# One summed product per group of four states: ScalarE scales GpSimd's k, GpSimd adds all four

**Profiler page.** The page is one execution under the profiler, slowest core; times in us unless marked ns, Lnnn a source line. Parts: engine busy times, 40 slices in busy tenths (PEclk is TensorE's granted clock), DMA queues, the critical chain, the costliest instruction groups (busy, mean ns, idle before and its releaser), DMA issues.

```text
span 742.7 us, 12238 instructions
## 1 busy us (share of the span) xinstructions
PE 635.0 (85%) x3704; PEld 472.8 (64%) x3704; DVE 583.5 (79%) x998; ACT 383.3 (52%) x702; POOL 463.2 (62%) x284
## 2 busy tenths in 40 slices
PE   3679988999699869987998799869987798798994
PEld 1257656676467656765666567656765576487994
DVE  5088799779777988797878798888779899777663
ACT  2645665286237724662566355735484341285662
POOL 1274449764894489448944894579466966155553
PEclk9869999999899989999999899999999999999998
DMA  4320132032302130223023301330042032325330
GB/s 163 126 117 0 69 118 72 0 116 72 100 0 116 72 100 0 105 81 99 0 74 112 100 0 47 139 99 0 2 169 77 24 143 93 121 80 144 95 100 15
DMA packets 24941, 58.69 MB, mean 79 GB/s; under 512 B 3118, under 2 KB 17458, under 8 KB 20800
## 3 DMA queue, kind: packets, MB, share of 16 engines
q1 hardware_dynamic: 21376, 50.40, 20.3%
q0 software_dynamic: 3088, 7.39, 2.8%
q10 hardware_dynamic: 432, 0.40, 0.2%
HBM read 49.47 MB, written 9.22 MB: 79 GB/s over the span
## 4 chain that ended last, share of the span: by engine, by line
PE 52%; DVE 15%; issue 12%; POOL 7%; ACT 7%; DMA 4%; DVEq 1%; SPq 1%; POOLq 0%; ACTq 0%
PE dv L539 19%; PE ysum L555 11%; PE bank L416 8%; DVE dv L987 4%; DVE prod L1006 4%; POOL big L1354 2%; PE bank L452 2%; PE bank L437 2%; PE bank L426 2%; PE bank L444 2%; PE ysum L668 2%; PE dv L654 2%; POOL rows_d L1394 2%; POOL prod L1375 2%; DVE k_pool L987 2%
## 5 line engine op out<-in xcount | busy, mean ns | idle before, releaser
L539 PEld LDWEIGHTS dv<-big,xcT 128*128 128x128 f32 x2048 | 264.8, 200 | 124.8 <-DVE prod L1006 70.2
L539 PE MATMUL dv<-big,xcT 128*128 128x129 f32 (+1 forms) x2048 | 284.4, 289 | 54.8 <-DVE prod L1006 54.7
L987 DVE TENSOR_TENSOR_SCAN dv<-dv,a_bar 128x512 f32<-128x512 f32 x192 | 232.5, 1219 | 36.5 <-PE dv L539 27.8
L812 ACT ACTIVATE a_bar<-dt,neg_a 128x512 f32<-128x512 f32 x256 | 168.3, 713 | 107.3 <-DVE dv L987 57.3
L1006 DVE SCALAR_TENSOR_TENSOR prod<-dv,inv_a,big 128x512 f32<-128x512 f32 x192 | 139.4, 726 | 16.1 <-POOL prod L1375 16.1
L1364 POOL TENSOR_TENSOR prod<-k_pool,big 128x1024 f32<-128x1024 f32 x32 | 75.5, 2358 | 103.3 <-DVE k_pool L987 103.3
L1354 POOL TENSOR_TENSOR big<-pack,bc_T 128x2064 f32<-128x2064 f32 x32 | 119.4, 3737 | 24.5 <-DVE bc_T L951 24.4
L1375 POOL TENSOR_TENSOR prod<-prod 128x1024 f32<-128x1024 f32 x31 | 73.1, 2359 | 35.3 <-DVE prod L1006 35.0
L987 DVE TENSOR_TENSOR_SCAN k_pool<-dv,a_bar 128x512 f32<-128x512 f32 x64 | 77.7, 1214 | 4.9 <-PE dv L539 4.9
L1369 POOL TENSOR_TENSOR prod<-prod 128x1024 f32<-128x1024 f32 x31 | 73.1, 2359 | 0.0
L555 PE MATMUL ysum<-prod,diag 128*128 128x512 f32 x128 | 68.5, 662 | 0.0
(11 more groups left out here) (177 smaller groups left out, 796.1 us busy)
## 6 DMA issues: line engine op xcount, KB each, us to landing
big<-c_scratch SPq DMA_DIRECT2D x32, 1024.0 KB, 5.6
big<-experts_d SPq DMA_DIRECT2D x8, 578.0 KB, 4.3
x_in<-x_d SPq DMA_DIRECT2D x8, 256.0 KB, 5.0
x_res<-x_d SPq DMA_DIRECT2D x8, 256.0 KB, 6.2
xcT<-rows_d SPq DMA_DIRECT2D x15, 129.0 KB, 2.1
skip<-rows_d SPq DMA_DIRECT2D x15, 129.0 KB, 2.2
gate_z<-rows_d SPq DMA_DIRECT2D x10, 129.0 KB, 2.1
rows_d<-pad POOLq DMA_DIRECT2D x1, 1032.0 KB, 10.9
```

Source lines behind the costliest of these rows:

```text
L539: last = nc.tensor.matmul(to[:, j * P:j * P + w], xcT[p][:, j, h * P:(h + 1) * P], delta[:, s, j, 0:w], start=(j == 0), stop=(j == TILES - 1),
L812: nc.scalar.activation(a_bar[(2 * s + h) % RING][:, :], dt[p][:, h, :], ACT.Exp, scale=neg_a[:, at:at + 1]).then_inc(abar_ready, 1)
L987: nc.vector.tensor_tensor_scan(to, dv[h][s % 2][:, :], a_bar[(2 * s + h) % RING][:, :], 0.0, ALU.add, ALU.mult).then_inc(scanned, 1)
```

**Old kernel.**

| | us |
|---|---|
| median of 3 runs | 742.12 (740.94 to 742.91) |
| the profiled execution, its own time | 744.54 |
| its span in the profile | 742.7 |
| TensorE matmul busy in it (PE) | 635.0 (85%) |
| VectorE (DVE) | 583.5 (79%) |
| GpSimd (POOL) | 463.2 (62%) |
| ScalarE (ACT) | 383.3 (52%) |
| from one subtraction for `y` to the next (starts 281.45 and 357.05) | 75.60 |

**Reference program.**

```python
# x: (8, 512, 128) float32; first a selective state-space layer, then a mixture of 8 experts
x_conv = silu(depthwise_conv4(x_in) + conv_b)            # x_in, z = split(layernorm(x) @ in_proj_w.T + in_proj_b)
dt_low, Bm, Cm = split(x_conv @ x_proj_w.T)              # 64, 16, 16
dt = softplus(dt_low @ dt_proj_w.T + dt_proj_b)
A = -exp(A_log).T                                        # 256 channels x 16 states
def step(h, inp):
    xt, dtt, Bt, Ct = inp
    A_bar = exp(dtt[..., None] * A)
    B_bar = (A_bar - 1.0) / safe_A * Bt[:, None, :]
    h = A_bar * h + B_bar * xt[..., None]
    y = einsum('bds,bs->bd', h, Ct) + D * xt
    return (h, y)
x = x + (scan(step) * silu(z)) @ out_proj_w.T + out_proj_b
# experts: the top one of 8 by layernorm(x) @ Wr + br
x = x + gate * (gelu(xn @ W1[e] + b1[e]) @ W2[e] + b2[e])
```

**Modification.** GpSimd's product enters the same sum as the other three: ScalarE multiplies `k_pool` in place by 1/A, GpSimd multiplies it by C and makes three additions per group (first, pool, last), and TensorE adds one sum per group and half with the identity. The matmuls with `diag` and their setup go; for the last group of the last batch TensorE adds the four products singly. The copy `bc_T` moves from state 10 to 11, the building of `delta` from states (1, 5, 11, 15) to (1, 5, 9, 12), where the second quarter is now built in its own batch, and the scatter of batch b-1 from state 15 to states 4 and 6 of the next batch, two tiles each. The loop over pairs of batches is written out on all five engines.

```diff
-GROUPS, TERMS = S // 4, 2
+GROUPS, TERMS = S // 4, 1
...
-        diag = sb("diag", [P, H, GROUPS, P])
...
-            with sp.Fori(0, (NB - 2) // 2) as i:
+            for i in range((NB - 2) // 2):
...
-            def add_term(n, g, term, tail=False):
-                if term == 0:
-                    pe.wait_ge(prod_pool, NP_ * n + g + 1)
-                elif tail:
-                    pe.wait_ge(prod_vec, H * NV * n + vec_halves(4 * g + 4))
-                else:
-                    pe.wait_ge(trio_added, GROUPS * n + g + 1)
-                if g == 0 and term == 0 and not early(n):
+            def add_group(n, g, h):
+
+                pe.wait_ge(quad_added, GROUPS * n + g + 1)
+                if g == 0 and h == 0 and not early(n):
                     pe.wait_ge(y_ready, n)
-                for h in range(H):
-                    weights = ident if term == 1 else diag[:, h, g, :]
-                    nc.tensor.matmul(ysum[:, h, :], weights, prod[(2, 3)[term]][:, h, :],
-                                     start=(g == 0 and term == 0), stop=(g == GROUPS - 1 and term == 1),
-                                     skip_group_check=True).then_inc(summed, 1)
+                nc.tensor.matmul(ysum[:, h, :], ident, prod[3][:, h, :], start=(g == 0), stop=(g == GROUPS - 1),
+                                 skip_group_check=True).then_inc(summed, 1)
 
             def body(b, p, first=False, last=False):
...
-                    if s >= 4 and s % 4 in (1, 2):
-                        add_term(b, s // 4 - 1, s % 4 - 1)
-                    elif s in (1, 2) and not first:
-                        add_term(b - 1, GROUPS - 1, s - 1)
+                    if s % 4 in (1, 2) and (s >= 4 or not first):
+                        add_group(*((b, s // 4 - 1) if s >= 4 else (b - 1, GROUPS - 1)), s % 4 - 1)
...
+            def scale_pool(n, s):
+
+                for h in range(H):
+                    act.wait_ge(scanned, 32 * n + 2 * s + h + 1)
+                    at = h * S + s
+                    nc.scalar.activation(k_pool[:, h, :], k_pool[:, h, :], ACT.Identity,
+                                         scale=inv_a[:, at:at + 1]).then_inc(pool_scaled, 1)
+
...
+                    if s % 4 == 3:
+                        scale_pool(b, s - 1)
...
-                            dve.wait_ge(summed, SUMS * n + 2 * TERMS * g)
+                            dve.wait_ge(summed, SUMS * n + H * TERMS * g)
...
-                    if n is not None and s == 10:
+                    if n is not None and s == 11:
                         copy_bcT(n)
...
             def times_c(n, s):
-                pool.wait_ge(scanned, 32 * n + 2 * s + 2)
+                pool.wait_ge(pool_scaled, H * NP_ * n + H * pool_before(s + 1))
                 pool.wait_ge(c_loaded[s // 4], 16 * (n + 1))
                 if not (early(n) and s < 4):
-                    pool.wait_ge(summed, SUMS * n + 2 * TERMS * (s // 4) - 2)
+                    pool.wait_ge(quad_added, GROUPS * n + s // 4)
                 nc.gpsimd.tensor_tensor(prod[2][:, :, :], k_pool[:, :, :],
                                         c_all[:, s:s + 1, :].to_broadcast([P, H, L]), ALU.mult).then_inc(prod_pool, 1)
 
-            def add_pair(n, g):
+            def add_first(n, g):
                 pool.wait_ge(prod_vec, H * NV * n + vec_halves(4 * g + 2))
                 nc.gpsimd.tensor_tensor(prod[1][:, :, :], prod[0][:, :, :], prod[1][:, :, :],
                                         ALU.add).then_inc(pair_added, 1)
 
-            def add_third(n, g):
+            def add_pool(n, g):
+                pool.wait_ge(pair_added, GROUPS * n + g + 1)
+                pool.wait_ge(prod_pool, NP_ * n + g + 1)
+                nc.gpsimd.tensor_tensor(prod[2][:, :, :], prod[1][:, :, :], prod[2][:, :, :],
+                                        ALU.add).then_inc(trio_added, 1)
+
+            def add_last(n, g):
+                pool.wait_ge(trio_added, GROUPS * n + g + 1)
                 pool.wait_ge(prod_vec, H * NV * n + vec_halves(4 * g + 4))
-                pool.wait_ge(pair_added, GROUPS * n + g + 1)
-                nc.gpsimd.tensor_tensor(prod[3][:, :, :], prod[1][:, :, :], prod[3][:, :, :],
-                                        ALU.add).then_inc(trio_added, 1)
+                nc.gpsimd.tensor_tensor(prod[3][:, :, :], prod[2][:, :, :], prod[3][:, :, :],
+                                        ALU.add).then_inc(quad_added, 1)
 
             def times_gate(t, p):
                 pool.wait_ge(y_ready, t + 1)
@@ -1386,11 +1389,11 @@
...
-            def scatter(t):
+            def scatter(t, tiles=range(TILES)):
                 pool.wait_ge(placed, 9 * t + 8)
                 pool.wait_ge(xn2_ready, t + 1)
                 pool.sem_inc(wait_carrier)
-                for j in range(TILES):
+                for j in tiles:
                     nc.gpsimd.indirect_dma_start(rows_d, bass.IndirectOffsetOnAxis(ap=slot_i[:, j:j + 1], axis=0),
                                                  row[:, j, :], None, bounds_check=ROWS - 1,
                                                  oob_is_err=False).then_inc(scattered, 16)
@@ -1400,31 +1403,31 @@
                 t = None if first else b - 1
                 for s in range(S):
                     if s % 4 == 0 and s > 0:
-                        add_third(b, s // 4 - 1)
+                        add_last(b, s // 4 - 1)
                     elif s == 0 and t is not None:
-                        add_third(b - 1, GROUPS - 1)
+                        add_last(b - 1, GROUPS - 1)
+                    if s % 4 == 3 and not (last and s == S - 1):
+                        add_first(b, s // 4)
                     if s % 4 == 3:
                         times_c(b, s - 1)
                     if s % 4 == 3 and not (last and s == S - 1):
-                        add_pair(b, s // 4)
+                        add_pool(b, s // 4)
                     if n is not None and s == 1:
                         rstd(n)
-                    if t is not None and s == 1:
-                        build_delta(b, 2)
+                    if t is not None and s in (1, 5, 9):
+                        build_delta(b, 1 + s // 4)
                     if t is not None and s == 3:
                         residual_bias(t)
                     if t is not None and s == 4:
                         times_gate(t, 1 - p)
-                    if t is not None and s == 5:
-                        build_delta(b, 3)
+                    if t is not None and t > 0 and s in (4, 6):
+                        scatter(t - 1, (s - 4, s - 3))
                     if t is not None and s == (8 if last else 9):
                         rstd_2(t)
-                    if n is not None and s == 11:
+                    if n is not None and s == 12:
                         build_delta(n, 0)
-                    if t is not None and s == (12 if last else 15):
+                    if last and s == 12:
                         scatter(t)
-                    if n is not None and s == 15:
-                        build_delta(n, 1)
 
             nc.gpsimd.memset(pad[:, :], 0.0).then_inc(pad_zero, 1)
             pool.wait_ge(pad_zero, 1)
@@ -1439,7 +1442,7 @@
             for g in range(4):
                 build_delta(0, g)
             body(0, 0, first=True)
-            with pool.Fori(0, (NB - 2) // 2) as i:
+            for i in range((NB - 2) // 2):
                 body(2 * i + 1, 1)
                 body(2 * i + 2, 0)
```

More of the change, by code:

```diff
@@ L272, in program @@
             sem("delta_ready"), sem("dv_ready"), sem("abar_ready"), sem("scanned"))
-        prod_vec, prod_pool, pair_added, trio_added, summed = (
-            sem("prod_vec"), sem("prod_pool"), sem("pair_added"), sem("trio_added"), sem("summed"))
+        prod_vec, prod_pool, pool_scaled, summed = (
+            sem("prod_vec"), sem("prod_pool"), sem("pool_scaled"), sem("summed"))
+        pair_added, trio_added, quad_added = sem("pair_added"), sem("trio_added"), sem("quad_added")
         y_ready, yg_ready, out_done, res_ready = sem("y_ready"), sem("yg_ready"), sem("out_done"), sem("res_ready")
@@ L630, in _ @@
             body(0, 0, first=True)
-            with pe.Fori(0, (NB - 2) // 2) as i:
+            for i in range((NB - 2) // 2):
                 body(2 * i + 1, 1)
@@ L687, in tiles @@
                             ranks(NB - 1)
-            for i in range(2):
-                pe.wait_ge(prod_vec, H * NV * (NB - 1) + vec_halves(S - 4 + i + 1))
+            for i in range(4):
+                if i == 2:
+                    turn_row(0, 0)
+                    turn_row(0, 1)
+                    pe.wait_ge(prod_pool, NP_ * NB)
+                else:
+                    pe.wait_ge(prod_vec, H * NV * (NB - 1) + vec_halves(S - 4 + i + 1))
                 for h in range(H):
-                    nc.tensor.matmul(ysum[:, h, :], ident, prod[i][:, h, :], start=False, stop=False,
```

(7 more changed lines are left out.)

**Effect.** Slower: a run takes 9.1% more time than it did.

| | before | after |
|---|---|---|
| median, us | 742.51 (4 runs) | 811.79 (4 runs, 808.27 to 820.94) |
| ratio, 95% interval | | 1.0913 (1.0867 to 1.0958) |
| from one subtraction for `y` to the next | 75.60 | 85.30 (starts 400.90 and 486.20) |

The change makes the kernel 9% slower. The 811.79 us include one slow execution, 820.94 us (span 819.1), which is also the profiled one; the ratio is taken without it, from four others with a median of 811.0 us.

A forecast was written before the change was run, and what follows sets the result against it. TensorE was taken to set the pace inside a batch, with three engines level afterwards. About 6.9 (matmuls) + 3 (schedule) - 4.9 (late scaling) = 5 us per batch, 35 us over seven batch distances, gave 707 us, between 685 and 732.

The forecast's parts named there:

- The schedule: At the batch's end: scatter no longer before GpSimd's delta gives back about 3 us per batch; constants also replace loop registers.
- The late scaling: ScalarE's order, state 6 behind the gate, perhaps state 10 behind the softplus: GpSimd's product about 10 us late; 4 to 5 us per batch charged.
- VectorE's wait for one buffer: After the late product, three additions follow one another and VectorE waits for buffer 1; within the 4 to 5 us charge.
- My strongest way to the other side: GpSimd, late and nearly full, holds VectorE 6 us or more at each late group: about 756 us; chance of slower 0.12.
- Eight matmul pairs' time on the chain: TensorE, each batch: removing the eight matmuls with diag, four pairs nearly all on the chain, gains 6.9 us.
- three engines level at 61 to 63 us per batch: Busy time per batch after the change: about 61 TensorE, 62 GpSimd, 63 VectorE, with ScalarE at 46.

**Why the prediction was wrong.**

**The main cause.** The scaling of GpSimd's k stands in ScalarE's in-order program behind work that isn't ready when k is: at state 6 behind the gate's silu passes, whose input TensorE delivers late, at state 10 behind normalise2, a copy and the softplus's first part. It runs 11.4 and 10.7 us after the scan. With only these two calls moved forward, every instruction kept, the kernel took 750.29 us, not 811.79; the kernel before takes 742.5.

**The schedule: right in size.** I expected 3 us per batch from re-timing scatter and delta, and something from writing out the batches. Alone these took the kernel from 742.65 to 726.45 us, 2.3 us for each of seven batch distances. Which of them gave it, and so whether my reason (the scatter no longer ahead of the delta) is the right one, no run shows.

**The late scaling: mechanism right, size wrong.** I saw from the trace of before that the product would be some 10 us late at state 6 and perhaps at state 10, and charged 4.9 us per batch. The two late places cost 61.5 / 7 = 8.8 us (33.4 us in all when state 6's call was moved alone, 28.1 more when state 10's followed), and the scaling in the better order still 17.5 / 7 = 2.5 us against a kernel that leaves it out (732.74 us), together 11.3. I took it that VectorE's wait for one buffer would be all. In the trace the delay passes round a ring: GpSimd's additions are late, VectorE and TensorE wait for them (3.4 and 5.8 us at the first place), TensorE's in-order program then has dt's projection late, the softplus starts late, and the next scaling stands behind the softplus. In each of the seven batches that prepare a next one, the two scalings run 10.0 to 11.5 and 9.7 to 14.0 us after their scans.

But the first delay doesn't make the second: with state 6's call moved alone, state 10's scaling still ran 10.3 us after its scan. Nor is the lateness itself the price: at state 6 GpSimd was busy with its own work for most of the 11.4 us and waited 2.8 for ScalarE, at state 10 9.7. And a part of state 10's cost lies outside the ring: with its scaling late, VectorE's pass that ends the softplus (`dt`) runs beside GpSimd's delta and addition and takes 2.91 us; with both calls moved, as in the kernel before, it takes 1.22. How much of the 28.1 us this is, no run separates. My strongest way to the other side, VectorE held at the two late groups, had the place and direction right, but at 14 us over before (756) it was too short by 56.

**Eight matmul pairs' time on the chain: worth nothing.** This step, 6.9 us of TensorE per batch taken as gained because they lay on the chain, failed outright, and it is the largest part of the miss. With the new sum and no scaling at all the kernel took 732.74 us against 726.45 with the old sum in the same schedule: 0.9 us per batch distance lost where 6.9 were to be gained. The trace of that kernel shows two things in place of the gain. GpSimd, busy 374.6 of 443.6 us in six batches, has at group 1 four scatter issues and a delta behind the gate and then product and additions without a gap, and TensorE's sum now waits for the last of them: the chain left TensorE (`dv` from 34.2% to 7.6% of it) and went to GpSimd. And TensorE's granted clock over six batches fell from 0.95 to 0.91, so that 54.8 us of matmuls left and its busy time fell by 19.3, from 67.3 to 64.1 us per batch and not to the 61 that I expected. I had set three engines level at 61 to 63 us per batch and not asked which one of them would have its work bunched in one group. How much of this the waits took and how much the clock, no run separates.

**The sum again, by runs.** Per batch distance: schedule -2.3, new sum +0.9, scaling +2.5, its place in ScalarE's program +8.8, together +9.9, or 69 us for seven, where -5 was forecast. Of the 14.9 us between, 7.8 are the matmuls (-6.9 forecast, +0.9 measured), 6.4 the scaling and its place (4.9 and 11.3) and 0.7 the schedule (-3 and -2.3). The terms are differences of whole kernels, and a term might be other in another order.

**Not the main cause.** GpSimd's third addition isn't it: all three are in the kernel of 732.74 us. There, though, the one addition more lengthens the chain at group 1 by 2.4 us, and how much of the new sum's missing gain that is no run separates. Nor is the loss a matter of the place at which TensorE takes the sum: a state later gave 805.09 us, and 58.9 us of waiting turned up at VectorE. With the third addition taken out and the late scaling left, but GpSimd's first addition behind its product, it was 835.65 us, with VectorE waiting 116 us: an independent operation queued behind a late one is late too. ScalarE shows the same in the changed kernel: it stood idle 3.28 us until the gate's second pass at 420.32, though k had been complete since 412.1. The Trainium skill, "Perfetto Trace Analysis", Tensor Engine Instruction (MATMUL, LD_WEIGHTS), calls ScalarE, VectorE and GpSimd strict FIFO; this trace agrees.

**What to carry to other kernels.**

When a step is moved to an engine with time to spare, look at what stands before it in that engine's program at the moment its input is ready; that ScalarE was busy only 52% of the time said nothing here, and two calls moved were worth 61.5 us of 812. Then look at what the next engine is doing at that moment: it was busy itself for most of one delay and waited out nearly all of the other. If the step lies in a loop between engines, don't charge one wait: follow the delay until it meets the same engine again. And before counting removed matmuls as gain, see which engine has the bunched work that becomes the chain next.

**What the runs showed of the hardware.**

With less work and more short waits TensorE was slower for each matmul. With its `diag` matmuls gone and idle time in their place (15.8 us before `dv` became 32.5, and 0 before `ysum` 15.0) the granted clock of six batches was 0.91 against 0.95, and a `ysum` record took 725 ns on the mean against 593 for the same records with the old sum. In the changed kernel, after 5.8 us without a matmul, a pair of them took 2.08 us at a granted clock of 0.50, and the next pair, 7 us later, 1.02 us. GpSimd's additions mostly kept their 2.35 us (second addition 2359 ns on the mean before and 2351 after). Once in each of seven batches, though, a delta and the first addition behind it took 4.65 and 3.34 us, where the others take 3.67 and 2.36, so the first addition's mean is 2580 ns. Each time both overlap VectorE's `dt` pass, which reads two SBUF tensors of 128x1024 and takes 2.91 us there; in the kernel before GpSimd stood idle during it (from 324.2 to 333.6 in the batch of 75.6 us), and it took 1.22. With both scalings moved forward an addition that starts 0.16 us after that pass took 3.28 us, while the pass kept its 1.21. The slowing stands only where the two overlap; no run varied the overlap by itself.
